# Three pairs of lead, and loop rounds of 12 and 16 pairs, in a sorted mixture of experts

### What is the reference?

```python
logits = flat @ router_w.T                      # 1024 tokens, 32 experts
scores = jnp.sqrt(jax.nn.softplus(logits))
_, idx = jax.lax.top_k(scores + expert_bias, 4)
topv = take_along_axis(scores, idx); topv /= topv.sum(1)
for e in range(32):                             # what is computed
    g = clip(flat @ gate_w[e].T, -7, 7); u = clip(flat @ up_w[e].T, -7, 7)
    out += probs[:, e] * ((silu(g) * u) @ down_w[e].T)
out += the same clamped swiglu with the shared expert
```

### What was edited?

The gate-up of a pair runs three pairs ahead. A pair's down projection moves to the start of the next pair's work. There are four clipped buffers and four output banks (the fourth is bank 1, so all x tiles are turned through bank 0). Two loop rounds of 12 pairs turn x tiles, two rounds of 16 do not. In the prologue the first gate-up stands right behind the first turned tile, and three gate-ups are there instead of two. Three of the four shared-expert projections stand among the last three pairs instead of one. The core of the diff (clip, gate and the ScalarE part follow the same order):

```diff
-UNROLL = 8
+LEAD = 3
+Y_BANKS = (5, 6, 7, 1)
+TURN_UNROLL, UNROLL = 12, 16
+SHARED_ORDER = (0, 2, 1, 3)
...
-                def pairs(at, count, turn):
-                    e = experts_of(at, count + 4)
+                def pairs(at, count, turn, first=False):
+                    e = experts_of(at + 1, count + 4)
                     for v in range(count):
-                        turn_hid(at + v, v % 2)
+                        if not first or v:
+                            down(at + (v - 1), v + 3, e[v])
+                        turn_hid(at + v, v)
                         if turn is not None:
-                            turn_x(v, v % XRING, turn + 16 * (v // XRING))
-                        gate_up(at + (v + 2), v % 2, e[4 + v])
-                        down(at + v, v % 2, e[2 + v])
+                            turn_x(v % XRING, turn + 16 * (v // XRING), at + (f * ST + v + 4))
+                        pe.wait_ge(clipped, at + (base + v + 2))
+                        gate_up(at + (v + LEAD), v + LEAD, e[v + 1 + LEAD])
...
-                for s in range(2):
-                    turn_x(s, s, nth(s))
-                for j in range(2):
-                    gate_up(j, j, e[2 + j])
-                    pe.wait_ge(xsT_kept, f * ST + j + 1)
-                    turn_x(2 + j, 2 + j, nth(2 + j))
-                    warm(8)
-                pairs(0, PEELED, nth(4))
+                for s in range(4):
+                    turn_x(s, nth(s), f * ST + s)
+                    if s == 3:
+                        pe.wait_ge(clipped, base + 1)
+                    if s != 1:
+                        gate_up(max(s - 1, 0), max(s - 1, 0), e[max(s - 1, 0)])
+                    warm(4)
+                pairs(0, PEELED, nth(4), True)
                 with pe.Fori(0, TURN_ROUNDS) as i:
-                    pe.wait_ge(experts_in, i * GROUP_DONE + 2 * GROUP_DONE)
-                    pairs(i * UNROLL + PEELED, UNROLL, i * (16 * UNROLL // XRING) + nth(4 + PEELED))
-                with pe.Fori(TURN_ROUNDS, ROUNDS) as i:
-                    pairs(i * UNROLL + PEELED, UNROLL, None)
-                last = NPAIR - 1
-                e = experts_of(last - 2, 8)
-                turn_hid(last - 2, last % 2)
-                gate_up(last, last % 2, e[4])
-                down(last - 2, last % 2, e[2])
-                for j in range(last - 1, NPAIR):
-                    turn_hid(j, j % 2)
-                    if j < last:
-                        shared_down(f, 0)
-                    down(j, j % 2, e[j - last + 4])
-                for b in range(1, 4):
-                    shared_down(f, b)
+                    pe.wait_ge(experts_in, i * GROUP_DONE + 3 * GROUP_DONE)
+                    pairs(i * TURN_UNROLL + PEELED, TURN_UNROLL, i * (16 * TURN_UNROLL // XRING) + nth(4 + PEELED))
+                with pe.Fori(0, ROUNDS) as i:
+                    pairs(i * UNROLL + STRAIGHT, UNROLL, None)
+                rest = NPAIR - LEAD
+                e = experts_of(rest + 1, LEAD + 1)
+                down(rest - 1, rest - 1, e[0])
+                for n in range(LEAD):
+                    turn_hid(rest + n, rest + n)
+                    shared_down(f, SHARED_ORDER[n])
+                    down(rest + n, rest + n, e[n + 1])
+                shared_down(f, SHARED_ORDER[LEAD])
...
                 def pairs(at, count, first=False):
-                    t = tiles_of(at, count + 4)
+                    t = tiles_of(at + 1, count)
                     for v in range(count):
-                        clip(at + (v + 2), v % 2)
-                        add_y(at + v, v % 2, t[1 + v], first and v == 0)
-                        gate(at + (v + 2), v % 2)
+                        clip(at + (v + LEAD), (v + LEAD) % 4)
+                        gate(at + (v + 2), (v + 2) % 4)
+                        add_y(at + v, v % 4, t[v], first and v == 0)
```

More of the change, by code:

```diff
@@ L36 @@
 PEELED = 4
[L37 to L41, removed]
+TURN_ROUNDS = (ST - 4 - PEELED) // TURN_UNROLL
+STRAIGHT = PEELED + TURN_ROUNDS * TURN_UNROLL
+ROUNDS = (NPAIR - LEAD - STRAIGHT) // UNROLL
+assert UNROLL % 4 == 0 and TURN_UNROLL % 4 == 0 and PEELED % 4 == 0
+assert PEELED + LEAD + TURN_UNROLL <= 3 * GROUP and PEELED + LEAD + TURN_ROUNDS * TURN_UNROLL <= E and GROUP * 4 == E and TURN_ROUNDS == 2
+assert STRAIGHT == ST - 4 and ROUNDS * UNROLL == NPAIR - LEAD - STRAIGHT
 HID = 4 * D
@@ L169, in macaron_block @@
         xsT = cut(2, KD, P)
-        guc = cut(2, 2 * I)
+        guc = cut(4, 2 * I)
         sg = cut(2, I)
@@ L173, in macaron_block @@
         hidT = cut(2, P)
+        assert cursor[0] <= 12288 - XRING * D
         xs_start = cursor[0] = 12288 - XRING * D
@@ L515, in mixture, with turn_x @@
                 invert(1, k_inverted)
-                def turn_x(s, r, loaded):
+                def turn_x(r, loaded, kept):
                     pe.wait_ge(xs_in[r], loaded)
+                    pe.wait_ge(xsT_kept, kept)
                     for k in range(KD):
-                        mm = pe.transpose(bank[s % 2][:, k * P:(k + 1) * P], xs[:, r, k * P:(k + 1) * P], ident[:])
+                        mm = pe.transpose(bank[0][:, k * P:(k + 1) * P], xs[:, r, k * P:(k + 1) * P], ident[:])
                     mm.then_inc(xs_turned, 1)
@@ L534, in gate_up @@
                 def gate_up(j, u, e):
-                    due = pe.lower_val(j + (base + 1))
+                    due = pe.lower_val(j + (f * (NPAIR + 1) + 1))
                     for k in range(KD):
-                        mm = pe.matmul(bank[2 + u][:, 0:2 * I], xsT[:, u, k, :], w_gu[:, bass.ds(e, 1), k, :],
+                        mm = pe.matmul(bank[2 + u % 2][:, 0:2 * I], xsT[:, u % 2, k, :], w_gu[:, bass.ds(e, 1), k, :],
                                        start=(k == 0), stop=(k == KD - 1))
@@ L546, in turn_hid @@
                     pe.wait_ge(hid_ready, j + (base + 1))
-                    pe.transpose(bank[4][:, 0:P], hid[:, u, :], ident[:]).then_inc(hid_turned, 1)
+                    pe.transpose(bank[4][:, 0:P], hid[:, u % 2, :], ident[:]).then_inc(hid_turned, 1)
                 def down(j, u, e):
                     due = pe.lower_val(j + (base + 1))
-                    pe.matmul(bank[5 + u][:, 0:D], hidT[:, u, :], w_d[:, bass.ds(e, 1), :], start=True, stop=True) \
+                    pe.matmul(bank[Y_BANKS[u % 4]][:, 0:D], hidT[:, u % 2, :], w_d[:, bass.ds(e, 1), :], start=True, stop=True) \
                         .wait_op(hidT_copied, due, "sem-ge").then_inc(y_done, 1)
-                def pairs(at, count, turn):
-                    e = experts_of(at, count + 4)
+                def pairs(at, count, turn, first=False):
+                    e = experts_of(at + 1, count + 4)
                     for v in range(count):
-                        turn_hid(at + v, v % 2)
+                        if not first or v:
+                            down(at + (v - 1), v + 3, e[v])
+                        turn_hid(at + v, v)
                         if turn is not None:
-                            turn_x(v, v % XRING, turn + 16 * (v // XRING))
-                        gate_up(at + (v + 2), v % 2, e[4 + v])
-                        down(at + v, v % 2, e[2 + v])
+                            turn_x(v % XRING, turn + 16 * (v // XRING), at + (f * ST + v + 4))
+                        pe.wait_ge(clipped, at + (base + v + 2))
+                        gate_up(at + (v + LEAD), v + LEAD, e[v + 1 + LEAD])
                 def shared_down(f, b):
@@ L576, in mixture @@
                 pe.wait_ge(pairs_ready, f + 1)
-                e = experts_of(0, 4)
+                e = experts_of(2, LEAD)
                 pe.wait_ge(sh_clipped, 2 * (f + 1))
                 warm(16)
-                for s in range(2):
-                    turn_x(s, s, nth(s))
-                for j in range(2):
-                    gate_up(j, j, e[2 + j])
-                    pe.wait_ge(xsT_kept, f * ST + j + 1)
-                    turn_x(2 + j, 2 + j, nth(2 + j))
-                    warm(8)
@@ L770, in mixture, with keep_x @@
                     nc.scalar.activation(sh_g[:, half, :], sh_g[:, half, :], ACT.Silu).then_inc(sh_silu, 1)
-                def keep_x(s, u):
+                def keep_x(s):
                     act.wait_ge(xs_turned, s + (f * ST + 1))
-                    nc.scalar.copy(xsT_all[:, bass.ds(s, 1)], bank[u][:, 0:D].rearrange("p (a k c) -> p a k c", a=1, k=KD)).then_inc(xsT_kept, 1)
+                    nc.scalar.copy(xsT_all[:, bass.ds(s, 1)], bank[0][:, 0:D].rearrange("p (a k c) -> p a k c", a=1, k=KD)).then_inc(xsT_kept, 1)
                 def tiles_of(at, count):
@@ L791, in silu @@
                     act.wait_ge(clipped, j + (base + 1))
-                    nc.scalar.activation(sg[:, u, :], guc[:, u, 0:I], ACT.Silu).then_inc(silu_done, 1)
+                    nc.scalar.activation(sg[:, u % 2, :], guc[:, u, 0:I], ACT.Silu).then_inc(silu_done, 1)
                 def pairs(at, count, keep):
-                    t = tiles_of(at + 4, count)
```

(61 more changed lines are left out.)

### What did one profiled run look like?

One profiled execution on the slowest core, in us unless ns is written; L12 is line 12 of the kernel. 1 busy time (PEld: TensorE's weight loads), 2 busy tenths in 40 slices (PEclk: granted clock), 3 DMA queues, 4 the chain that ended last, 5 costly groups with the idle time before them and its releaser, 6 DMA issues.

```text
span 459.6 us, 7847 instructions
## 1 busy us (share of the span) xinstructions
PE 383.4 (83%) x2244; PEld 300.2 (65%) x2245; DVE 303.2 (66%) x825; ACT 199.7 (43%) x586; POOL 185.8 (40%) x202
## 2 busy tenths in 40 slices
PE   6995999999999708887999999867899999999900
PEld 6685787887877507353568657736688887777700
DVE  5489466677777659977116506588566767777737
ACT  1305366665545215446523433224366665455321
POOL 4027655523666527451002000125755531666625
PEclk9897699999999958989899999987699999999965
DMA  7973386550222272000000100010222210222284
GB/s 251 404 284 119 88 287 212 165 177 34 82 85 86 81 272 93 1 1 0 0 0 1 46 0 1 1 47 0 81 83 74 82 50 13 88 83 81 92 324 145
DMA packets 19418, 46.14 MB, mean 100 GB/s; under 512 B 3648, under 2 KB 7872, under 8 KB 19392
## 3 DMA queue, kind: packets, MB, share of 16 engines
q1 hardware_dynamic: 13248, 29.03, 18.0%
q0 software_dynamic: 6144, 16.79, 11.2%
HBM read 34.27 MB, written 11.53 MB: 100 GB/s over the span
## 4 chain that ended last, share of the span: by engine, by line
PE 66%; DVE 16%; DMA 5%; issue 5%; POOL 5%; ACT 2%; SPq 0%; DVEq 0%; POOLq 0%; ACTq 0%
PE bank L538 25%; PE bank L552 12%; PE bank L653 6%; PE bank L660 5%; DVE x_tok L1173 4%; PE bank L632 4%; PE bank L547 4%; PE bank L522 3%; DMA arena<-y_rows 3%; POOL arena L372 3%; PE bank L434 3%; DVE arena L996 2%; DMA arena<-n_rows,x_row 1%; DVE arena L1197 1%; PE bank L455 1%
## 5 line engine op out<-in xcount | busy, mean ns | idle before, releaser
L538 PE MATMUL bank<-w_gu,arena 128*128 x504 | 133.6, 389 | 0.2 <-ACT arena L784 0.2
L538 PEld LDWEIGHTS bank<-w_gu,arena 128*128 128x128 f32 x504 | 87.6, 194 | 11.7 <-ACT arena L784 1.0
L389 POOL DMA_INDIRECT y_rows<-arena,y_row x64 | 62.3, 973 | 62.5 <-DVE arena L1131 59.7
L381 POOL DMA_INDIRECT arena<-n_rows,x_row x64 | 62.1, 971 | 45.1 <-PE bank L522 38.5
L1111 DVE TENSOR_SCALAR arena<-bank 128x256 f32<-128x256 f32 x126 | 53.5, 425 | 38.8 <-PE bank L538 36.7
L1131 DVE SCALAR_TENSOR_TENSOR arena<-arena,again,bank 128x256 f32 x126 | 60.5, 480 | 25.4 <-PE bank L552 24.1
L552 PE MATMUL bank<-w_d,arena 128*128 x252 | 75.4, 381 | 0.7 <-ACT arena L788 0.7
L792 ACT ACTIVATE arena<-arena 128x128 f32<-128x128 f32 x126 | 39.0, 310 | 75.4 <-DVE arena L1111 75.2
L434 PE MATMUL bank<-upper,ones 128*128 128x128 bf16 x506 | 38.1, 246 | 20.0 <-DVE var_eps L1191 15.0
L362 POOL TENSOR_TENSOR rstd<-var_eps,neg_half 128x4 f32<-128x4 f32 (+1 forms) x11 | 11.6, 1060 | 104.1 <-DVE var_eps L964 92.2
L552 PEld LDWEIGHTS bank<-w_d,arena 128*128 128x128 f32 x252 | 47.5, 190 | 8.5 <-ACT arena L788 2.2
(11 more groups left out here) (154 smaller groups left out, 481.9 us busy)
## 6 DMA issues: line engine op xcount, KB each, us to landing
w_gu<-in_wgu SPq DMA_DIRECT2D x16, 512.0 KB, 6.5
arena<-y_rows SPq DMA_DIRECT2D x16, 512.0 KB, 5.5
w_d<-in_wd SPq DMA_DIRECT2D x16, 256.0 KB, 7.4
n_rows<-n_tok SPq DMA_DIRECT2D x4, 512.0 KB, 5.9
w_sq<-in_wsq SPq DMA_DIRECT2D x5, 256.0 KB, 2.7
x_tok<-in_x SPq DMA_DIRECT2D x2, 512.0 KB, 4.1
arena<-n_rows,x_row POOLq DMA_INDIRECT x64, 2.8
w_key<-in_wkey SPq DMA_DIRECT2D x2, 512.0 KB, 3.7
```

Source lines behind the costliest of these rows:

```text
L381: nc.gpsimd.indirect_dma_start(out=xs[:, s % XRING, :], out_offset=None, in_=n_dram, in_offset=bass.IndirectOffsetOnAxis(ap=x_row[:, s:s + ...
L389: nc.gpsimd.indirect_dma_start(out=y_dram, out_offset=bass.IndirectOffsetOnAxis(ap=y_row[:, s:s + 1], axis=0), in_=y_all[:, s, :], in_offs ...
L538: mm = pe.matmul(bank[2 + u][:, 0:2 * I], xsT[:, u, k, :], w_gu[:, bass.ds(e, 1), k, :], start=(k == 0), stop=(k == KD - 1))
```

### What were the times without the change?

| what | before |
|---|---|
| median of 3 runs (lowest to highest) | 462.4 us (461.94 to 462.88) |
| the profiled execution, and its span | 461.38 us, 459.6 us |
| TensorE busy | 383.4 us, 83% of the span |
| VectorE, ScalarE, GpSimd busy | 303.2, 199.7, 185.8 us |
| gate-up to gate-up of the next pair, x tiles turned, inside a round (chain: 364 to 365 us) | 1.63 us |
| the same across the start of a repeated round (365.44 to 367.87 us) | 2.43 us |
| the same on entry into the first loop (338.10 to 340.23 us) | 2.13 us |

### What did the forecast say?

The prediction took TensorE to bound the pair stages; per mixture 2.1 us saved at round starts plus 0.6 in the prologue, less about 1.2 in the tail, gave 1.5, 3 us in all: 459.2 us expected, 80% between 455.8 and 463.0.

### What happened to the run time?

New time over old: 1.0888, so slower.

The changed kernel takes 503.06 us (median of 4 runs, 502.04 to 504.26) against 462.17 us for the kernel before on the same chip: a ratio of 1.0888, 95% interval 1.0849 to 1.0927. It is 41 us slower.

A forecast was written before the change was run, and what follows sets the result against it.

The forecast's parts named there:

- the price of a round's start: Round starts, loop entry and exit with their register loads: 6.4 us per mixture before, 4.3 after.
- 0.04 us for each added number: Register loads at round starts: cost per load, estimated from 0.43 us for 8 loads against 0.6 for 12.
- The rival named in the prediction: Twice-as-long rounds pay loads and instruction supply in full, tail loss stays, prologue gains nothing: 464.8 us; chance of slower 0.17.
- every 1.41 us: Pair stages inside a round: TensorE-bound pairs keep following each other every 1.41 us; more lead shortens no pair.
- the round starts and the exit: Loop entries, repeats and exit per mixture: from 6.4 us to 4.3, saving 2.1 us.
- The prologue and the tail: Per mixture: earlier first gate-up and a third gain 0.6 us; two more shared projections before the last down projection lose about 1.2.
- All three terms: Per mixture: round starts save 2.1 us, earlier and third gate-ups gain 0.6, later shared projections lose about 1.2.
- the prediction's sum: Whole kernel: net saving of 1.5 us per mixture, 3 us in all, since both chains run through these stages.

### Why was the prediction wrong?

**The main cause.** The change moved the place where each round's register loads begin from a multiple of 4 numbers to one number past it. Such a load then takes about 0.23 us for each number (VectorE: 12 numbers in 2.74 us, 16 in 3.6 to 3.8); from a multiple of 4 it took 0.36 us for 4 numbers and 0.86 for 12, so 0.25 us for each four more. With its tables stored one place earlier, so that the reads of the rounds begin on a multiple of 4 again, the changed kernel takes 455.6 us instead of 503.1; the kernel before takes 461.7 us beside it. So the change without the moved reads is a gain of 1.3%, which the loads buried. The opposite edit, the kernel before with its reads one place off, takes 510.5 us.

**The step that failed** is the price of a round's start: 6.4 us per mixture before and 4.3 after, worked out with 0.04 us for each added number. Of the 4.3, 4.0 are for the four starts and 0.3 for the exit. The chain of the changed kernel shows 26.3 us lost at the four starts of the first mixture (4.8 + 6.4 + 7.4 + 7.7). The numbers to be loaded were counted, but the diff also moved the address of each load by one number, and that was passed over. The price of a load was taken from loads that all begin at a multiple of 4, and carried over to loads that do not. For reads from a multiple of 4 the estimate was not far off: TensorE's loads of 16 and 20 numbers took 1.11 and 1.36 to 1.49 us in the kernel with the reads aligned again, 0.06 to 0.1 us for each number more. A slip beside it, of no weight: 3 us less than 462.4 is 459.4 us, and the forecast said 459.2.

**How loads of 4 to 5 us cost 5 to 8 us a start.** In the changed kernel three things add up. First, at the first round without x tiles TensorE stood still for 4.11 us, while its load of 20 numbers took 4.74 us. Second, it then ran for 2.92 us at a granted clock of 0.50 (the 1.2 GHz level), on work that takes 1.41 us at full clock: 1.5 us more. In the kernel with the reads aligned again the gap at such a start is 0.65 to 0.75 us, and its stretch over the same rounds of the second mixture has a granted clock of 1.00:

```profile
375.00:423.00 48.00, 46.59 (x231) 38.85 (x230) 36.03 (x98) 26.19 (x99) 25.86 (x27) 1.00 0.20 69
```

Third, VectorE's load did not begin until 117.09 us, 2 us after TensorE's load had ended (115.10). VectorE first adds the round's last pair, and in the new order that pair's down projection stands behind TensorE's load. VectorE's 3.62 us held the next hidden rows back, and TensorE waited 1.35 us more, up to 121.57 us. So the lead of three pairs was used up. With TensorE's reads alone aligned the kernel takes 471.7 us: 31 us went with TensorE's slow loads and what follows from them, and the last 16 us go when the reads of VectorE and ScalarE are aligned too.

**The rival named in the prediction**, that longer rounds pay for their loads and instruction supply in full (464.8 us), named the right place and was far too small. Its instruction supply is refuted as the main cause: the aligned kernel has the same rounds and jumps, and waits 0.66 us at the start where the changed one waits 4.26. The Trainium skill, "Runtime: NRT & Kernel Launch", section "Instruction fetch mechanics", says that a taken branch to a target outside the current window of two pages makes the engine fetch the page before it goes on; no large wait of that kind shows at these starts.

**What held.** Inside a round pairs still follow each other every 1.41 us where no x tile is turned (1.62 us where one is), TensorE-bound, in every kernel here. The smaller terms can be read in the aligned kernel, where the loads do not hide them. From the gate-up of the fourth pair to the last one it takes 92.5 and 92.6 us in the two mixtures, against 95.7 and 95.4 before: the round starts and the exit gave back 3.2 and 2.8 us where 2.1 was forecast. By the chain its four starts in the first mixture lose about 3.5 us, and its exit nothing that the chain shows (4.3 forecast for both).

The prologue and the tail have to be read with care. With a lead of three, one turn of hidden rows and one down projection (0.54 us by the chain) move from the stretch before the fourth gate-up to the stretch behind the last one; that is neither a gain nor a loss. From the first gather to the fourth gate-up it takes 10.9 us in both mixtures, against 13.3 and 12.4 before; without the moved 0.54 us that is a gain of 1.8 and 0.9 us, where 0.6 was forecast. The last scatter of the second mixture starts 6.49 us after the last gate-up (423.11 to 429.60 us), against 5.03 before (430.24 to 435.27 us); without the moved 0.54 us that is a loss of 0.9 us (an estimate, as the gain is), where 1.2 was forecast. All three terms had the right sign and came out better than forecast: the change without the moved reads saves 6.1 us, and the prediction's sum gave 3.

### What carries over to other kernels?

When a table in SBUF is read into registers with one load per loop round, place its rows so that every round's read begins at a multiple of four 4-byte numbers, and give it a whole number of fours, as every fast load here had; where an index shift would break that, shift the stored table instead, which here needed no further instruction in the program. When a diff changes an offset by one, look at what the offset feeds before counting how often it is used. A load at a loop's start is paid by each engine that does one, and an order that puts one engine's last result of the round behind another's load pays them one after another; after a gap of 4.11 us TensorE also ran at half its clock for the next 2.9 us.

### What did the runs show of the hardware that was not expected?

- A register load of 12 numbers took 0.85 to 1.08 us when it began at a multiple of 4 numbers, and 2.72 to 3.30 us when it began one past it (VectorE, rounds of 8). One and two past were alike (16 numbers on TensorE: 3.81 and 3.81 us); three past was tried only for loads of 3 numbers. A multiple of 8 is not needed: in the aligned kernel TensorE's reads of 16 numbers from places 4 and 16 of its table took 1.12 and 1.11 us.
- The price is that of the whole load: a misaligned start does not only add one more group of four, it makes every number cost 0.21 to 0.25 us in the changed kernel's rounds.
- The start is not all. Loads of 3 numbers took 0.75 to 1.00 us from every start. VectorE's last read in the aligned kernel holds 3 numbers and begins at a multiple of 4: it took 0.88 us in the first mixture and 0.77 in the second, where its read of 4 from such a place took 0.59 and 0.36. So the fast loads began at a multiple of 4 and held whole fours; other counts that are no multiple of 4 were not run from such a start. The reads of 4 and of 3 numbers in the second mixture:

```profile
L1132 DVEq TENSOR_LOAD <-t_tab x1: 356/356/356, 330.2 to 330.2; - x1
...
L1132 DVEq TENSOR_LOAD <-t_tab x1: 768/768/768, 424.8 to 424.8; - x1
```

- The Trainium skill, "Runtime: NRT & Kernel Launch", section "Instruction fetch mechanics", gives about 200 ns per register even for bulk loads, told of the register loads that the runtime puts in. The loads here that begin off a multiple of 4 lie near it (2.74 us for 12 numbers); the aligned ones cost 0.07 us a number (0.86 us for 12), and there the measurement decides.
- The Trainium skill, "SBUF — State Buffer", section "Door 1: The DMA port swizzle", tells of 16-byte lines with a penalty for each access that crosses to a new line. The fast starts here all lie at multiples of 4 numbers, 16 bytes. But crossings alone do not explain the price: the 3 numbers above lie within one group of four from such a start, and still took longer than 4. What makes a load slow is not shown by any run.
